# A layer-norm, rotation and binarized FFN kernel: rows of tiles 0 and 1 on GpSimd, a slot for each absolute sum of the first weight, new order of the first tiles

### What is the reference?

```python
xn = layernorm(x)                                   # rows of 1024
# attention part, one matrix G (64x64) and one code per batch of 4096 rows
h_mean = mean(xn, axis=1)                           # per batch
params = h_mean @ omega_proj_w.T + omega_proj_b     # 2016 values
G      = I + om + om@om/2 + om@om@om/6              # om: antisymmetric, from params
lie    = (xn[..., :64] @ G) @ omega_out_w.T + omega_out_b
vq     = code nearest to vq_in(h_mean), through vq_proj_out_w
attn   = rmsnorm(xn + 0.1*lie + 0.05*vq) * norm_w
# FFN with binarized weights: alpha = mean(|w|, axis=1), bw = alpha*sign(w)
h      = gelu(xn @ (alpha1*sign(w1)).T + b1)        # 1024 -> 4096
ffn    = h @ (alpha2*sign(w2)).T + b2               # 4096 -> 1024
out    = x + attn + ffn
```

### Which lines change?

GpSimd makes the bf16 rows of tiles 0 and 1 (`row`) straight behind each `rs`, and the running sum `acc` of the first eight groups (`add_rows`), as a multiply in place and an add. ScalarE's `rows` and VectorE's `accum` are gone for these. Each transposed half is copied back by a fixed engine: half 1 by ScalarE, half 0 by VectorE, but both halves by ScalarE for groups 0 to 2 of tile 0. The 32 absolute sums have a slot each (`wab`, 8, and the new `wab2`, 24, float32), so `red` waits for no earlier sum; the room comes from a smaller scratch for GpSimd's DMA descriptors. The transposes of tile 1 stand one place earlier in TensorE's order (two groups at i = 4), the sums of the first two groups of `alpha1` behind blocks 0 and 1 instead of 1 and 3. VectorE's and ScalarE's orders follow; signs run one block less ahead. Two small loads move from GpSimd's queue to ScalarE's.

```diff
-TR_AT = {4: (0,), 5: (1,), 6: (2,), 7: (3,)}
+TR_AT = {4: (0, 1), 5: (2,), 6: (3,)}
-ALPHA_AT = {1: 0, 3: 1, 6: 2, 7: 3, 8: 4, 9: 5, 11: 6, 14: 7, 17: 8, 19: 9, 22: 10}
+ALPHA_AT = {0: 0, 1: 1, 5: 2, 7: 3, 8: 4, 9: 5, 11: 6, 14: 7, 17: 8, 19: 9, 22: 10}
+ALPHA_BEHIND = {8: 3, 10: 4, 12: 5, 16: 6, 22: 7, 29: 8, 31: 9}
 def signs_by(i):
     if i < LAG:
-        return i + 4
+        return max(4, i + 3)
-    nc = bass.Bass("TRN2", target_bir_lowering=False)
+    nc = bass.Bass("TRN2", target_bir_lowering=False, dynamic_dma_scratch_size=4096)
+    wab2 = sb("wab2", [128, 24 * 128], F32)
+    def wabslot(i):
+        return wab[:, 128 * i: 128 * (i + 1)] if i < 8 else wab2[:, 128 * (i - 8): 128 * (i - 7)]
-    def tr_by_act(t, j):
-        return j == 2 if t == 0 else j % 2 == 1
+    def tr_by_act(t, j, hf):
+        return hf == 1 or (t == 0 and j < 3)
...
     # gpsimd_prog
+        def row(gg):
+            t, j = gg // 4, gg % 4
+            if t == 1:
+                g.wait_ge(pe_tr, 2 * j + 2)
+            g.drain()
+            g.tensor_scalar(rowbuf(t, j), pslot(gg), stt[:, rc(gg): rc(gg) + 1], stt[:, nmc(gg): nmc(gg) + 1],
+                            ALU.mult, ALU.add).then_inc(pool_row, 1)
+        def add_rows(gg):
+            g.drain()
+            if gg == 0:
+                g.tensor_scalar(acc[:], pslot(gg), stt[:, rc(gg): rc(gg) + 1], None, ALU.mult).then_inc(pool_acc, 1)
+            else:
+                g.tensor_scalar(pslot(gg), pslot(gg), stt[:, rc(gg): rc(gg) + 1], None, ALU.mult)
+                g.drain()
+                g.tensor_tensor(acc[:], acc[:], pslot(gg), ALU.add).then_inc(pool_acc, 1)
         for gg in range(8):
             rs(gg)
+            row(gg)
+            if gg == 3:
+                add_rows(0)
+        for gg in range(1, 8):
+            add_rows(gg)
...
     # vector_prog
         def red(i):
             v.wait_ge(ld_w1[i % 8], 16 * (i // 8 + 1))
-            if i >= 8:
-                v.wait_ge(pe_al, group_of(i - 8) + 1)
...
-        copy_tr(0, 0)
-        copy_tr(0, 1)
-        copy_tr(0, 3)
         red(0)
         red(1)
+        red(2)
+        copy_tr(0, 3)
+        red(3)
+        alpha(0)
         stats(4)
-        alpha(0)
         stats(5)
-        red(2)
-        red(3)
+        alpha(1)
         stats(6)
-        alpha(1)
+        copy_tr(1, 0)
         stats(7)
-        copy_tr(1, 0)
         red(4)
+        copy_tr(1, 1)
         red(5)
         copy_tr(1, 2)
         alpha(2)
+        copy_tr(1, 3)
         red(6)
         red(7)
...
     # scalar_prog
+        s.dma_start(out=eyef[:], in_=eye_h[:, :]).then_inc(ld_eye, 16)
+        s.dma_start(out=b1c[:], in_=b1_h[:, :]).then_inc(ld_b1, 16)
...
-        rows(0, 0)
+        copy_tr(0, 0)
+        copy_tr(0, 1)
         sgn(0)
-        for j in range(1, 4):
-            rows(0, j)
         copy_tr(0, 2)
-        for i in range(1, 4):
-            sgn(i)
+        sgn(1)
+        copy_tr(0, 3)
+        sgn(2)
+        sgn(3)
         for i in range(32 + LAG):
...
-            if i < 4:
-                rows(1, i)
-            if i in (4, 6):
-                copy_tr(1, i - 3)
+            if 2 <= i < 6:
+                copy_tr(1, i - 2)
```

More of the change, by code:

```diff
@@ L244, in build_program @@
     pool_rs = sem("pool_rs"); pool_r2 = sem("pool_r2"); pool_cbn = sem("pool_cbn"); pool_vq = sem("pool_vq")
+    pool_row = sem("pool_row"); pool_acc = sem("pool_acc")
     def xn_of(t):
@@ L294, in trbank, with tr_count @@
         return KB[(3, 4, 5, 0, 1, 2, 6, 7)[n]] if t == 0 else KB[(3, 4, 5, 7)[n % 4]]
-    def tr_by_act(t, j):
-        return j == 2 if t == 0 else j % 2 == 1
-    def tr_count(t, j, act):
-        return sum(2 for tt in range(2) for jj in range(4) if (tt, jj) <= (t, j) and tr_by_act(tt, jj) == act)
+    def wabslot(i):
+        return wab[:, 128 * i: 128 * (i + 1)] if i < 8 else wab2[:, 128 * (i - 8): 128 * (i - 7)]
+    def tr_by_act(t, j, hf):
+        return hf == 1 or (t == 0 and j < 3)
+    def tr_count(t, j, hf, act):
+        return sum(1 for tt in range(2) for jj in range(4) for h in range(2)
+                   if (tt, jj, h) <= (t, j, hf) and tr_by_act(tt, jj, h) == act)
     def rowbuf(t, j):
@@ L316, in prep_load @@
             if 8 <= g < 11:
-                sy.wait_ge(dve_acc, 8)
+                sy.wait_ge(pool_acc, 8)
             elif g >= 11:
-                sy.wait_ge(dve_acc, g - 2)
+                sy.wait_ge(dve_acc, g - 10)
             sy.dma_start(out=pslot(g), in_=x_h[128 * g: 128 * (g + 1), :]).then_inc(p_landed(g)[0], 16)
@@ L330, in xb_load @@
             if 4 * t + j >= 10:
-                sy.wait_ge(act_xnb, 4 * t + j - 1)
+                sy.wait_ge(act_xnb, 4 * t + j - 9)
             else:
@@ L356, in turn @@
         def turn(t, j):
-            sy.wait_ge(act_xnb, 4 * t + j + 1)
+            sy.wait_ge(act_xnb, 4 * t + j - 7)
             sy.wait_ge(pe_h1, 32 * t)
@@ L367, in def_load @@
             else:
-                sy.wait_ge(dve_acc, NGRP)
+                sy.wait_ge(dve_acc, NGRP - 8)
             sy.dma_start(out=xslot(d, j),
@@ L485, in store_def @@
                         in_=xslot(d, j), accum_op=ALU.add).then_inc(st_d[e % 3], 16)
-        g.dma_start(out=eyef[:], in_=eye_h[:, :]).then_inc(ld_eye, 16)
-        g.dma_start(out=b1c[:], in_=b1_h[:, :]).then_inc(ld_b1, 16)
+        def row(gg):
[13 more added lines that the diff above has]
+                g.tensor_tensor(acc[:], acc[:], pslot(gg), ALU.add).then_inc(pool_acc, 1)
         g.wait_ge(dve_init, 1)
@@ L560, in tr @@
         def tr(t, j):
-            t_.wait_ge(act_xnb, 4 * t + j + 1)
+            t_.wait_ge(pool_row, 4 * t + j + 1)
             b = rowbuf(t, j)
@@ L566, in tr @@
                 if t == 1 and j >= 2:
-                    if tr_by_act(1, j - 2):
-                        t_.wait_ge(act_tr, tr_count(1, j - 2, True) - 1 + hf)
+                    if tr_by_act(1, j - 2, hf):
+                        t_.wait_ge(act_tr, tr_count(1, j - 2, hf, True))
                     else:
-                        t_.wait_ge(dve_tr, tr_count(1, j - 2, False) - 1 + hf)
+                        t_.wait_ge(dve_tr, tr_count(1, j - 2, hf, False))
                 bank = trbank(t, j, hf)
@@ L585, in h1 @@
             if m == 0 and t < 2:
-                t_.wait_ge(dve_tr, tr_count(t, 3, False))
-                t_.wait_ge(act_tr, tr_count(t, 3, True))
+                t_.wait_ge(dve_tr, tr_count(t, 3, 1, False))
+                t_.wait_ge(act_tr, tr_count(t, 3, 1, True))
             if m == 0 and t >= 2:
@@ L694, in tensor_prog @@
                 for w in range(a, b):
-                    e = w % 8
-                    mm = t_.matmul(KB[6][:, w - a: w - a + 1], wab[:, 128 * e: 128 * (e + 1)], ones128[:, 0:1],
+                    mm = t_.matmul(KB[6][:, w - a: w - a + 1], wabslot(w), ones128[:, 0:1],
                                    start=True, stop=True)
@@ L759, in accum @@
             v.wait_ge(pool_rs, g + 1)
+            if g == 8:
+                v.wait_ge(pool_acc, 8)
             if g % 32 == 0:
@@ L777, in red @@
             v.wait_ge(ld_w1[i % 8], 16 * (i // 8 + 1))
-            if i >= 8:
-                v.wait_ge(pe_al, group_of(i - 8) + 1)
-            v.tensor_reduce(wab[:, 128 * (i % 8): 128 * (i % 8 + 1)],
+            v.tensor_reduce(wabslot(i),
                             w1slot(i).rearrange("p (h c) -> p h c", c=8),
@@ L790, in copy_tr @@
         def copy_tr(t, j):
-            for hf in range(2):
+            for hf in [h for h in range(2) if not tr_by_act(t, j, h)]:
                 v.wait_ge(pe_tr, 8 * t + 2 * j + hf + 1)
@@ L973, in vector_prog @@
         alpha(2)
+        copy_tr(1, 3)
         red(6)
         red(7)
[L976 to L993, removed]
+        for i in range(8, 32):
+            red(i)
+            if i in ALPHA_BEHIND:
+                alpha(ALPHA_BEHIND[i])
         done["acc"] = 8
@@ L1079, in sgn @@
             if i == 40:
-                s.wait_ge(dve_acc, 8)
+                s.wait_ge(pool_acc, 8)
             s.activation(dst, src, AF.Sign, saturate=False).then_inc(act_sgn, 1)
@@ L1097, in rows @@
             n = 4 * t + j
[L1098 to L1102, removed]
+            src = xbr[:, D * (j % 2): D * (j % 2 + 1)]
+            s.wait_ge(ld_xb[j % 2], 16 * (2 * (t - 2) + j // 2 + 1))
             s.wait_ge(pool_rs, n + 1)
-            if t == 1:
-                s.wait_ge(pe_tr, 2 * j + 2)
             if n in (8, 9):
@@ L1113, in copy_tr @@
         def copy_tr(t, j):
-            for hf in range(2):
+            for hf in [h for h in range(2) if tr_by_act(t, j, h)]:
                 s.wait_ge(pe_tr, 8 * t + 2 * j + hf + 1)
@@ L1122, in head @@
             if t < 2:
-                s.wait_ge(dve_tr, tr_count(t, 3, False))
-                s.wait_ge(act_tr, tr_count(t, 3, True))
+                s.wait_ge(dve_tr, tr_count(t, 3, 1, False))
+                s.wait_ge(act_tr, tr_count(t, 3, 1, True))
             else:
```

### What does the profiler show before the change?

The page is one execution under the profiler, slowest core; times in us unless marked ns, Lnnn a source line. Parts: engine busy times, 40 slices in busy tenths (PEclk is TensorE's granted clock), DMA queues, the critical chain, the costliest instruction groups (busy, mean ns, idle before and its releaser), DMA issues.

```text
span 1867.2 us, 24544 instructions; the slowest of 8 cores (1861.9 to 1867.2 us)
## 1 busy us (share of the span) xinstructions
PE 1831.5 (98%) x8432; PEld 898.1 (48%) x8528; DVE 837.8 (45%) x1073; ACT 686.6 (37%) x857; POOL 224.5 (12%) x483
## 2 busy tenths in 40 slices
PE   5999999999999999999999999999999999999998
PEld 3554445454454544445444454544545445454453
DVE  6756455474455455376323134435344443223232
ACT  5785014032250523505225053442524425053240
POOL 2000134101213122000000001101011010000000
PEclk9999999999999999999999999999999999999999
DMA  8656455494415245284311215426153260402101
GB/s 260 209 168 229 132 163 162 130 246 123 154 39 165 102 121 161 46 228 139 107 52 46 101 46 138 111 58 169 23 146 103 57 156 8 130 23 80 57 1 45
DMA packets 114769, 216.34 MB, mean 116 GB/s; under 512 B 65733, under 2 KB 65830, under 8 KB 114650
## 3 DMA queue, kind: packets, MB, share of 16 engines
q1 hardware_dynamic: 102554, 171.55, 32.3%
q0 software_dynamic: 12096, 43.22, 7.9%
HBM read 158.12 MB, written 41.94 MB: 107 GB/s over the span
## 4 chain that ended last, share of the span: by engine, by line
PE 96%; issue 2%; DVE 1%; DVEq 1%; ACT 0%; DMA 0%; POOL 0%; POOLq 0%; ACTq 0%
PE K L592 47%; PE K L608 44%; PE K L707 2%; PE K L623 1%; PE K L624 1%; PE K L719 0%; PE K L696 0%; PE K L573 0%; DMA pring<-x 0%; PE K L675 0%; PE K L674 0%; DVEq L1043 0%; DVEq L753 0%; ACT g L1092 0%; DVE preb L848 0%
## 5 line engine op out<-in xcount | busy, mean ns | idle before, releaser
L608 PE MATMUL K<-s2T,g 128*128 128x512 fp8e4 x3904 | 850.0, 379 | 1.9 <-DVE tmp L823 1.9
L592 PE MATMUL K<-xn_a,s1T 128*128 128x512 bf16 x3750 | 839.0, 380 | 7.2 <-DVE xn_a L794 1.2
L1092 ACT ACTIVATE g<-K,b1c_s,alpha 128x512 bf16<-128x512 f32 x512 | 396.0, 774 | 644.6 <-PE K L592 633.1
L592 PEld LDWEIGHTS K<-xn_a,s1T 128*128 128x128 fp8e4 x3840 | 435.0, 113 | 400.7 <-issue 9.2
L608 PEld LDWEIGHTS K<-s2T,g 128*128 128x128 bf16 x3904 | 381.0, 98 | 463.5 <-issue 6.0
L823 DVE SCALAR_TENSOR_TENSOR tmp<-K,alpha 128x512 f32<-128x512 f32 x96 | 66.3, 690 | 307.7 <-PE K L608 307.6
L837 DVE TENSOR_TENSOR preb<-preb,K 128x512 f32<-128x512 f32 x64 | 43.8, 685 | 301.4 <-PE K L624 301.4
L848 DVE SCALAR_TENSOR_TENSOR preb<-preb,rstd,gamma_rep 128x1024 f32<-128x1024 f32 x64 | 82.0, 1281 | 163.7 <-POOL rstd L470 163.7
L1110 ACT ACTIVATE xnb<-xbr,stt 128x1024 bf16<-128x1024 f32 x56 | 67.9, 1235 | 124.4 <-DMA xbr<-x 70.8
L1143 ACT ACTIVATE preb<-zbuf,stt 128x1024 f32<-128x1024 f32 x48 | 59.3, 1235 | 119.2 <-DMA zbuf<-x 115.7
L477 POOL DMA_DIRECT2D out<-zbuf x55 | 31.2, 568 | 518.2 <-DVE zbuf L831 465.5
(11 more groups left out here) (157 smaller groups left out, 728.7 us busy)
## 6 DMA issues: line engine op xcount, KB each, us to landing
pring<-x SPq DMA_DIRECT2D x75, 512.0 KB, 3.8
xbr<-x SPq DMA_DIRECT2D x56, 512.0 KB, 5.3
out<-zbuf POOLq DMA_DIRECT2D x55, 512.0 KB, 3.2
wreg<-opwz SPq DMA_DIRECT2D x64, 384.0 KB, 5.7
zbuf<-x SPq DMA_DIRECT2D x48, 512.0 KB, 4.5
wreg<-w2t SPq DMA_DIRECT2D x32, 512.0 KB, 4.5
wreg<-w1t SPq DMA_DIRECT2D x16, 512.0 KB, 5.2
out<-pring POOLq DMA_DIRECT2D x16, 512.0 KB, 5.8
```

The lines of the kernel that those rows point to most:

```text
L592: mm = t_.matmul(bank[:, :], s1v[:, m, :, c], src[:, 512 * c: 512 * (c + 1)], start=(c == 0), stop=(c == 7))
L608: mm = t_.matmul(bank[:, :], gsrc[:, 512 * k + 128 * j: 512 * k + 128 * (j + 1)], s2T[:, D * k + 512 * hf: D * k + 512 * (hf + 1)], start= ...
L1092: s.activation(g_of(t)[:, 512 * m: 512 * (m + 1)], KB[q % 3][:, :], AF.Gelu, bias=b1c[:, m: m + 1], scale=alpha1[:, m: m + 1]).then_inc(ac ...
```

### How fast was the old version?

| | |
|---|---|
| time, median of 3 | 1868.08 us (1866.71 to 1868.36) |
| profiled execution: span of the slowest core (core 4) | 1867.2 us |
| spans of the 8 cores | 1861.9 to 1867.2 us |
| TensorE busy | 1831.5 us, 98% of the span |
| VectorE, ScalarE, GpSimd busy | 837.8, 686.6, 224.5 us |
| share of TensorE in the chain that ended last | 96% |
| one `rows` pass of ScalarE, 128x1024 float32 to bf16 (line 1110) | 1235 ns |
| one absolute sum of VectorE, 128x1024 (line 780) | 1208 ns |
| one pass of VectorE over 128x1024 float32, one tensor input (line 761) | 750 ns |
| the same with two tensor inputs (line 763) | 1266 ns |
| one `rs` of GpSimd, four small operations, first to last | about 1.4 us |

### What was predicted before the run?

TensorE was taken to bound the kernel. A gain of 9.3 us in all ahead of 52.8 us, 1.4 us of it at the start, less 0.8 us for late sums or loads, gave 1859.6 us, range 1855.5 to 1865.5.

### Did it help?

The kernel needs nearly the same time, 0.38% less.

| | before | after |
|---|---|---|
| time, median of 4 | 1868.22 us (1866.71 to 1869.09) | 1861.70 us (1861.53 to 1862.19) |
| ratio | | 0.9962, 95% interval 0.9948 to 0.9976 |
| spans of the 8 cores in the profiled execution | 1861.9 to 1867.2 us | 1854.9 to 1860.1 us |
| TensorE busy on the slowest core | 1831.5 us | 1832.4 us |

The account below looks back on a forecast made before the run.

Parts of the forecast that it names:

- That only the stretch ahead of 52.8 us counts, and that nothing behind takes the gain back: From 52.8 us TensorE runs blocks at full clock, 1.73 us each; only earlier changes move the end, and gains stay.
- The ramp's length: Blocks of tile 0 with tile 1's transposes and sums, from about 19.4 us, end near 43.5 in place of 52.8 us.
- The low clock: In the ramp, TensorE's granted clock of 0.54 for 8.8 us goes away, about 4 of the 9.3 us gained.
- The reason given for the ramp: Rows off ScalarE, sooner `alpha1` of the first groups and earlier transposes shorten the ramp; 9.3 us gained in all.
- The start of the blocks at 19.4 us, 1.4 us sooner: GpSimd ends tile 0's last row at about 17.5 us, not 18.4; blocks start near 19.4 us, not 20.8.
- The pass of GpSimd: GpSimd's pass for one row of tile 0, over 128x1024, was put at ScalarE's 1.24 us.
- a wait for the third row: On GpSimd, between the fourth mean at 14.3 us and the last row's end at about 17.5 us; no own size.
- a margin of 0.8 us: Taken off the 9.3 us gained, for sums or loads that come late.
- The way in which it could have ended slower: GpSimd's pass takes some 5 us: tile 0's row 4 near 32 us, ramp 12 us late, about 1875 us; slower 0.06.

### Why was the prediction right, and where not?

**The main cause of the measured outcome** is the order of the work around tile 1, not the engine that makes its rows. Before, ScalarE's copies of two transposed groups of tile 1 stood behind GELUs that waited for `alpha1`, which was made late; TensorE waited 1.8 us for the copy of the second group and 2.3 us for that of the last, and on seven of eight cores its granted clock fell to half (0.54 between 43 and 52 us on the slowest core), for the first time 0.0 to 1.4 us behind the end of the wait of 1.8 us. With nothing changed but the transposes and these copies one place earlier, the ninth block of tile 0 began at 46.9 us in place of 50.6 us and the kernel took 0.9978 of its time; with that pair alone put back in the changed kernel it began at 48.1 us in place of 44.8 us (ratio 0.9983 in place of 0.9962).

Most of these 3.7 us are the clock. From the first block to the ninth the one core of the kernel before that kept the full clock took 27.1 us, the seven others 30.6 us on average, and the kernel with only the order changed 26.5 us. In the three kernels in which the copies stood behind those GELUs the clock fell on 23 of 24 cores, in the five in which they did not it fell on none of 40 (one profiled execution each).

**That only the stretch ahead of 52.8 us counts, and that nothing behind takes the gain back**: right. From the ninth block to the end both kernels took 1813 us (1813.28 and 1813.22 on average over the cores), and TensorE was busy 1831.5 and 1832.4 us. One reading in it was off: on the slowest core of before the full clock was not back at 52.8 us but at 54.1 us (windows of TensorE's clock, third number from the end):

```profile
52.00:54.00 2.00, 1.78 (x5) 0.68 (x5) 0.00 (x0) 1.33 (x2) 0.00 (x0) 0.50 0.14 57
54.00:56.00 2.00, 2.00 (x13) 1.27 (x12) 0.44 (x2) 0.58 (x2) 0.00 (x0) 0.98 0.00 0
```

**The ramp's length**: the total was right, its terms less so. It was given as about 24 us from the first block to the ninth (19.4 to 43.5 us), and it measured 24.04 us on average, 24.15 us on the slowest core; behind the first two blocks the clock stayed full, as forecast. But the terms as listed add up to 44.4 us and not to 43.5 us, that is 25.0 us. The first two blocks were put at 7.0 us and took 6.0 us on the slowest core, a group of transposes at 0.6 us and took 0.44 us up to the next instruction, the waits at 1.5 us and took 1.8 us. That the slip in the sum and these prices cancel to 0.1 us is luck. The low clock was put at about 4 us of the gain; between the cores that lost the clock and the one that kept it the difference is 3.0 us.

**The reason given for the ramp**: half wrong. The forecast named three things in one breath, the rows off ScalarE, earlier `alpha1`, earlier transposes. The first contributed nothing measurable to the time: with the rows of tile 1 back on ScalarE the changed kernel kept its whole gain (ratio 0.9962, interval 0.9948 to 0.9977), and with all eight rows on GpSimd as the only change the kernel before stayed where it was (1.0003, 0.9992 to 1.0014), a ramp shorter by 1.4 us behind a start later by 2.9 us. The step that failed reads ScalarE as short of time because TensorE waited for it. The timeline of before shows it idle for 1.76 us, behind a GELU that stood ahead of the copy that TensorE waited for.

The rest of the gain, about 2 us at the ninth block (46.9 to 44.8 us), comes with the remaining parts of the change. In the kernel with only the transposes and copies moved, block 7 waits 1.39 us for a GELU that waits for the third `alpha1`; in the changed kernel, where that sum stands one block earlier, this wait is gone. This part was read in the traces and not run by itself. That the bigger room for the absolute sums made it is excluded: with the ring of eight back the ninth block began at 45.0 us and the ratio was 0.9964.

**The start of the blocks at 19.4 us, 1.4 us sooner**: this step failed. The first block began at 20.80 us on average, 0.4 us later than before, and at 22.08 us on the slowest core, 2.7 us later than forecast. Two things make that up. The larger one, about 2.1 us, was in no term: the first rows of `x` came later. VectorE's first statistics on the slowest core, before and then after:

```profile
5.39 0.69 DVE L751 BATCH_NORM_STATS2 st<-pring 128x6 f32<-128x512 f32 x1 [0.70 <-DMA pring<-x]
```

```profile
7.49 0.69 DVE L777 BATCH_NORM_STATS2 st<-pring 128x6 f32<-128x512 f32 x1 [2.81 <-DMA pring<-x]
```

On each core of the changed kernel the first block begins 14.6 to 14.8 us behind these statistics. With `x` as early as before it would have begun near 20.0 us on the slowest core (an estimate, 5.4 and 14.6 us), 0.8 us sooner than before and not 1.4 us.

The remaining 0.6 us is a term that was mis-sized. The pass of GpSimd was priced rightly (1.24 us put, 1.19 us measured). But `rs` and the row of a group run in series on GpSimd, 2.70 us for each of four groups (its timeline, slowest core of the changed kernel):

```profile
10.77 1.19 POOL L499 TENSOR_SCALAR xnb<-pring,stt 128x1024 bf16<-128x1024 f32 x1 [0.21 <-DVE mv L782]
...
13.48 1.19 POOL L499 TENSOR_SCALAR xnb<-pring,stt 128x1024 bf16<-128x1024 f32 x1 [0.20 <-issue]
...
16.18 1.20 POOL L499 TENSOR_SCALAR xnb_x<-pring,stt 128x1024 bf16<-128x1024 f32 x1 [0.19 <-issue]
...
18.88 1.20 POOL L499 TENSOR_SCALAR xnb_x<-x0last,stt 128x1024 bf16<-128x1024 f32 x1 [0.19 <-issue]
```

The fourth row ends 9.3 us after the first begins, whenever VectorE has the fourth mean; the forecast counted from that mean (14.3 us) and allowed only "a wait for the third row". In the kernel before VectorE's means and ScalarE's rows ran side by side with `rs`.

Two effects of a side edit, the small loads of identity and bias moved from GpSimd's queue to ScalarE's, were in no term of the sum. It gains: with the loads back on GpSimd the power of the first group there stood idle for 2.6 us and the first block came at 22.9 us on average, 2.1 us later. And it costs: in each of the four profiled kernels with the loads on ScalarE's queue, VectorE's first statistics began later than 6.3 us on four or five of eight cores, at 7.5 us on the latest; in the four kernels with the loads on GpSimd they began between 4.7 and 5.6 us on every core, also in the one where only these loads differ. In the changed kernel the late cores are those with the longest spans (1859.8 to 1860.1 us; the others 1854.9 to 1856.9 us), and the time is that of the slowest core. Their first block is 1.6 us later than that of the others; the spans differ by 3.8 us, so some 2 us of that arise behind the ninth block, and why is open.

**The sum.** The forecast was 1859.6 us, 8.5 us gained; it was 1861.7 us, 6.5 us gained. On the slowest cores the ninth block moved from 52.8 to 46.2 us, by 6.6 us, where 9.3 us less a margin of 0.8 us were forecast. The ninth block came 2.7 us later than the 43.5 us of the forecast, as the first one did; the margin took up 0.8 us of that, and 1.9 us are missing.

**The way in which it could have ended slower**, a GpSimd pass of 5 us, did not occur for the rows, at 1.19 us.

### What carries over to other kernels?

When an engine waits for a pass of another, look at what stood right ahead of that pass: if the other engine was idle there, behind an instruction that waited for something else, its order is at fault; here a second engine for its work gained nothing (ratio 1.0003), and one place in the order gained 3.7 us. An instruction that closes a loop over several engines (sum, scale, activation) belongs behind the ready work that others wait for. When a stage moves to an engine that makes its inputs too, count the series on that engine over all groups and not from the last input.

### What did the runs show of the hardware?

GpSimd's price for one pass over 128x1024 depends strongly on its form (groups of GpSimd in the changed kernel up to 90 us: busy us and mean ns of one):

```profile
L507 POOL TENSOR_SCALAR x1buf<-x1buf,stt 128x1024 f32<-128x1024 f32 x4 | 11.4, 2843 | 0.7 <-issue 0.7
L509 POOL TENSOR_TENSOR acc<-acc,x1buf 128x1024 f32<-128x1024 f32 x4 | 9.5, 2365 | 0.6
...
L499 POOL TENSOR_SCALAR xnb<-x1buf,stt 128x1024 bf16<-128x1024 f32 x2 | 2.4, 1196 | 0.4 <-DVE mv L782 0.2 <-issue 0.2
```

Multiply and add from float32 to bf16 took 1.20 us, less than ScalarE's 1.24 us for the same rows; a multiply alone from float32 to float32 took 2.84 us, where VectorE took 0.75 us; the add of two tensors took 2.37 us, where VectorE takes 1.23 us. The Trainium skill, "GPSIMD Engine Reference", section "4.1 Engine selection", puts GpSimd at about half of VectorE's speed with two inputs and at roughly line rate with one. The trace agrees for two inputs (2.37 to 1.23 us). With one input it differs for the multiply alone (2.84 to 0.75 us); for the form of the rows (1.20 us) no trace here has a pass of VectorE. Whether the type of the output or the form makes the multiply slow, no run here separates. In the ramp TensorE waited for none of these passes of the running sum.

Where GpSimd issued the two small loads itself (four kernels, the one before among them), its power for the first group stood idle for 2.6 to 3.9 us, and in all 32 traces of their cores it began 0.22 us behind the landing of the second of these loads (kernel before, slowest core: landed at 10.29 us, power at 10.51 us). Right ahead of the power stands a `g.drain()` (line 459 of the kernel before), whose record on that core runs from 7.11 to 10.41 us. An earlier power of the same kernel with no drain between (line 490, 2.85 us) ran straight behind the two issues. With the loads on ScalarE's queue the power of the first group followed within 0.14 us. So the drain points at the landing of GpSimd's own loads as what it waits for; no run left the drain out. The Trainium skill, "DMA: Bandwidth & Descriptors", section "SWDGE vs HWDGE vs iDMA", says that for loads issued by GpSimd a core of GpSimd computes the descriptors. No run here shows when it does so.

The same program fell to half the clock on seven cores and not on the eighth, though this one had the same waits (1.01, 1.77 and 2.26 us), and the first two of them at times within the range of the others (37.0 and 41.0 us; the others 36.1 to 38.4 and 40.1 to 42.4 us). What decides it, no run here separates; what it costs is 3.0 us, more than the longest of the waits.
